# Two more MLP chunks kept, the second sequence's sums two chunks later, and a new order at the start of the last attention

### What is the reference?

```python
# x, ctx: (16, 128, 512) float32
x = x + attention(layernorm(x) @ w_qkv + b_qkv, causal-like mask) @ w_ao + b_ao      # 16 heads of 32
x = x + cross_attention(layernorm(x), ctx) @ w_co + b_co                             # 16 heads of 32
x = x + gelu(layernorm(x) @ w1 + b1) @ w2 + b2                                       # 512 -> 2048 -> 512
q, k, v = x @ Wq + bq, ctx @ Wk + bk, ctx @ Wv + bv                                  # 32 query heads of 16, 8 key heads
out = softmax(q k / 4 + mask) v @ Wo + bo + x
return (out - mean) / sqrt(var + 1e-6) * gamma + beta                                # the last norm
```

### What was edited?

Six chunks have room instead of four; TensorE still makes four ahead. The sums of the second sequence come two chunks after those of the first, so six of them, not four, are left when the first sequence's sum is complete, and they stand among the first steps of the last attention. The units from number 14 on are rounded four chunks later than before. The 4 KB of each partition that the two more chunks take are freed by the last norm's scale and shift, which are no longer loaded with the rows of the MLP but into the cross norm's place, by a load of 512 KB that stands in SyncE's queue behind unit 13 and ahead of the store of the last attention's keys. The orders of the four engines in the first tiles of the last attention are laid out anew.

```diff
@@ -49,6 +49,8 @@
 STAGES = 4
 RING = 6
 SPLIT_BEFORE_MLP = 2 * RING
+UNIT_AT_CHUNK = {n - SPLIT_BEFORE_MLP + (0 if n < SPLIT_BEFORE_MLP + 2 else 4): n
+                 for n in range(SPLIT_BEFORE_MLP, len(SPLIT_UNITS))}
 FIRST_PLAIN = 4
 PLAIN_RING = 5
 WARM_START = 24
@@ -59,7 +61,8 @@
 KEPT_BY_DVE = (7, 8, 9, 15, *range(16, 30))
 LAST_CROSS = TILES[CROSS] - 1
 VALUE_WIDTH = {SELF: 32, CROSS: 32, GROUPED: 48}
-H_RING = 4
+H_RING = 6
+HIDDEN_AHEAD = 4
 
 
 COLS = [("bk", CROSS, C), ("bk", SELF, C), ("bq", SELF, C), ("bq", CROSS, C), ("b1", MLP, M), ("bq", GROUPED, C),
@@ -76,8 +79,8 @@
     ROW_AT[_kind, _ph] = sum(n for _, _, n in ROWS[:len(ROW_AT)])
 NROWS = sum(n for _, _, n in ROWS)
 
-ROW_HOME = {("bo", GROUPED): ("bo", SELF)}
-ROWS_HELD = ROW_AT["bo", GROUPED]
+ROW_HOME = {("bo", GROUPED): ("bo", SELF), ("ln_s", GROUPED): ("ln_s", CROSS), ("ln_b", GROUPED): ("ln_b", CROSS)}
+ROWS_HELD = ROW_AT["ln_s", GROUPED]
 
 ROW_LOADS = [(SELF, "bv", None), (CROSS, "bv", None), (MLP, "ln_s", None)]
 
@@ -179,7 +182,7 @@
         rows_shifted = sem("rows_shifted")
         ctx_loaded = sem("ctx_loaded")
         rows_loaded = [sem(f"rows_loaded{i}") for i in range(len(ROW_LOADS))]
-        last_rows_loaded = sem("last_rows_loaded")
+        last_rows_loaded, last_scale_loaded = sem("last_rows_loaded"), sem("last_scale_loaded")
         mask_loaded = {ph: sem(f"mask_loaded{ph}") for ph in mask}
         unit_loaded = [sem(f"unit_loaded{i}") for i in range(STAGES)]
         plain_loaded = [sem(f"plain_loaded{i}") for i in range(FIRST_PLAIN + PLAIN_RING)]
@@ -405,6 +408,10 @@
                     load_plain(sp, n + 1)
 
 
+            sp.wait_ge(normed, ln_at(CROSS, B - 1) + 1)
+            at, home = ROW_AT["ln_s", GROUPED], ROW_AT["ln_s", CROSS]
+            sp.dma_start(rows[:, home:home + 2 * D],
+                         a["rows"][at:at + 2 * D].partition_broadcast(P)).then_inc(last_scale_loaded, 16)
             sp.wait_ge(kept["k"], count(("k", GROUPED, 0)))
             sp.dma_start(k_dram.rearrange("n c t -> c n t"), k_raw[:, :]).then_inc(keys_stored, 16)
 
@@ -503,8 +510,9 @@
             pool.wait_ge(last_rows_loaded, 16)
             add_bias(GROUPED, 0)
             divide(pool, nc.gpsimd.tensor_tensor, GROUPED, 0)
+            divide(pool, nc.gpsimd.tensor_tensor, GROUPED, 1)
             add_bias(GROUPED, 1)
-            for n in range(1, TILES[GROUPED] - 1):
+            for n in range(2, TILES[GROUPED] - 1):
                 divide(pool, nc.gpsimd.tensor_tensor, GROUPED, n)
             for b in range(B):
                 root(GROUPED, b)
@@ -648,14 +656,16 @@
 
             for m in range(M):
                 gelu(m)
-                if SPLIT_BEFORE_MLP + m < len(SPLIT):
-                    round_unit(act, SPLIT_BEFORE_MLP + m)
+                if m in UNIT_AT_CHUNK:
+                    round_unit(act, UNIT_AT_CHUNK[m])
             warm_table(ACT.Exp)
             keep_rows(GROUPED, 0)
             exponentials(GROUPED, 0)
             exponentials(GROUPED, 1)
+            exponentials(GROUPED, 2)
+            exponentials(GROUPED, 3)
             keep_rows(GROUPED, 1)
-            for n in range(2, 7):
+            for n in range(4, 7):
                 exponentials(GROUPED, n)
             keep_pair(act, nc.scalar.copy, 0)
             exponentials(GROUPED, 7)
@@ -994,8 +1004,10 @@
 
             for m in range(M):
                 hidden_parts(m)
-                if SPLIT_BEFORE_MLP + m - 2 < len(SPLIT):
-                    rest_of_unit(dve, SPLIT_BEFORE_MLP + m - 2)
+                if m < HIDDEN_AHEAD:
+                    rest_of_unit(dve, SPLIT_BEFORE_MLP - 2 + m)
+                elif m in UNIT_AT_CHUNK:
+                    rest_of_unit(dve, UNIT_AT_CHUNK[m])
             def add_hidden(b):
                 dve.wait_ge(bias_added, ln_at(MLP, b) + 1)
                 dve.wait_ge(*((first_sum_made, 1) if b == 0 else (chunk_used, M)))
@@ -1010,28 +1022,28 @@
             row_max(GROUPED, 0)
             row_max(GROUPED, 1)
             keep_queries(GROUPED, 1, 0)
-            add_hidden(1)
             keep_queries(GROUPED, 2, 0)
             reciprocals(GROUPED, 0)
             row_max(GROUPED, 2)
             row_max(GROUPED, 3)
+            add_hidden(1)
             keep_queries(GROUPED, 3, 0)
             keep_tile(0)
             reciprocals(GROUPED, 1)
+            row_max(GROUPED, 4)
+            reciprocals(GROUPED, 2)
+            row_max(GROUPED, 5)
             keep_queries(GROUPED, 0, 1)
-            reciprocals(GROUPED, 2)
-            row_max(GROUPED, 4)
-            row_max(GROUPED, 5)
+            keep_tile(1)
+            reciprocals(GROUPED, 3)
             keep_queries(GROUPED, 1, 1)
-            reciprocals(GROUPED, 3)
             keep_queries(GROUPED, 2, 1)
-            keep_tile(1)
+            row_max(GROUPED, 6)
+            keep_tile(2)
+            keep_queries(GROUPED, 3, 1)
             reciprocals(GROUPED, 4)
-            row_max(GROUPED, 6)
-            keep_queries(GROUPED, 3, 1)
             row_max(GROUPED, 7)
             reciprocals(GROUPED, 5)
-            keep_tile(2)
             keep_tile(3)
             reciprocals(GROUPED, 6)
             row_max(GROUPED, 8)
@@ -1068,7 +1080,7 @@
             divide(dve, nc.vector.tensor_tensor, GROUPED, TILES[GROUPED] - 1)
             moments(GROUPED, 0)
             keep_pair(dve, nc.vector.tensor_copy, 6)
-            dve.wait_ge(rows_loaded[2], 16)
+            dve.wait_ge(last_scale_loaded, 16)
             center(GROUPED, 0)
             normalise(GROUPED, 0)
             add_output(GROUPED, 1)
@@ -1405,40 +1417,44 @@
                     mm.then_inc(chunk_used, 1)
                 return mm
 
-            for m in range(H_RING):
+            late = H_RING - HIDDEN_AHEAD
+            for m in range(HIDDEN_AHEAD):
                 hidden_chunk(m)
             pe.wait_ge(o_kept, outputs_kept(CROSS, B - 1))
-            for m in range(M - H_RING):
-                for b in range(B):
-                    add_chunk(m, b)
-                hidden_chunk(m + H_RING)
-
-            for m in range(M - H_RING, M):
+            for m in range(M - HIDDEN_AHEAD):
+                add_chunk(m, 0)
+                if m >= late:
+                    add_chunk(m - late, 1)
+                hidden_chunk(m + HIDDEN_AHEAD)
+
+            for m in range(M - HIDDEN_AHEAD, M):
                 mm = add_chunk(m, 0)
             mm.then_inc(first_sum_made, 1)
+            add_chunk(M - 6, 1)
+            turn_rows(GROUPED, 0)
+            add_chunk(M - 5, 1)
+            queries(GROUPED, 0, 0)
             add_chunk(M - 4, 1)
-            turn_rows(GROUPED, 0)
-            add_chunk(M - 3, 1)
-            queries(GROUPED, 0, 0)
-            add_chunk(M - 2, 1)
             scores_grouped(0)
-            add_chunk(M - 1, 1)
             queries(GROUPED, 1, 0)
             queries(GROUPED, 2, 0)
+            add_chunk(M - 3, 1)
             scores_grouped(1)
+            add_chunk(M - 2, 1)
+            add_chunk(M - 1, 1)
+            turn_probs(GROUPED, 0)
+            queries(GROUPED, 3, 0)
             turn_rows(GROUPED, 1)
-            queries(GROUPED, 3, 0)
-            turn_probs(GROUPED, 0)
+            scores_grouped(2)
             queries(GROUPED, 0, 1)
-            scores_grouped(2)
+            turn_probs(GROUPED, 1)
             queries(GROUPED, 1, 1)
             queries(GROUPED, 2, 1)
-            turn_probs(GROUPED, 1)
             scores_grouped(3)
+            turn_probs(GROUPED, 2)
             queries(GROUPED, 3, 1)
-            turn_probs(GROUPED, 2)
+            turn_probs(GROUPED, 3)
             attend_grouped(0)
-            turn_probs(GROUPED, 3)
             scores_grouped(4)
             turn_probs(GROUPED, 4)
             attend_grouped(1)
```

### What did one profiled run look like?

The page is one execution under the profiler, slowest core; times in us unless marked ns, Lnnn a source line. Parts: engine busy times, 40 slices in busy tenths (PEclk is TensorE's granted clock), DMA queues, the critical chain, the costliest instruction groups (busy, mean ns, idle before and its releaser), DMA issues.

```text
span 180.2 us, 3915 instructions; the slowest of 8 cores (178.7 to 180.2 us)
## 1 busy us (share of the span) xinstructions
PE 163.9 (91%) x1304; PEld 129.5 (72%) x1304; DVE 129.1 (72%) x473; ACT 103.6 (57%) x343; POOL 53.3 (30%) x57
## 2 busy tenths in 40 slices
PE   6796998999999989895979999999999999999960
PEld 6686997876479449754859898998987787566520
DVE  0658559978556998777887565665941799999963
ACT  2047721987953447796472653636341599999600
POOL 3200000474370059463450000000002085666202
PEclk9999999999999999999999999999999999999996
DMA  5889999989980098000245669794000000000011
GB/s 145 239 284 290 305 279 248 284 292 331 326 262 24 4 175 317 34 4 0 72 163 133 249 205 264 223 293 185 4 0 2 0 0 4 4 0 4 2 58 58
DMA packets 8903, 25.95 MB, mean 144 GB/s; under 512 B 1076, under 2 KB 2868, under 8 KB 8628
## 3 DMA queue, kind: packets, MB, share of 16 engines
q1 hardware_dynamic: 8884, 25.72, 47.1%
HBM read 25.06 MB, written 0.66 MB: 143 GB/s over the span
## 4 chain that ended last, share of the span: by engine, by line
PE 62%; DVE 13%; DMA 7%; ACT 7%; issue 6%; POOL 3%; SPq 1%; POOLq 1%; DVEq 0%; ACTq 0%
PE ps L1110 43%; PE ps L1220 6%; DMA cols<-in_cols 5%; ACT t L553 4%; PE ps L1206 3%; DMA stage<-in_units 3%; DVE t L849 2%; PE ps L1274 2%; PE ps L1309 2%; PE ps L1188 2%; DVE ps L831 2%; PE ps L1244 2%; POOL t L345 2%; DVE w_lo L290 1%; PE ps L1095 1%
## 5 line engine op out<-in xcount | busy, mean ns | idle before, releaser
L553 ACT ACTIVATE t<-t,neg_max 128x128 f32<-128x128 f32 x128 | 49.6, 390 | 7.9 <-DVE neg_max L849 7.6
L345 POOL TENSOR_TENSOR t<-t,recip 128x512 f32<-128x512 f32 x30 | 31.0, 1039 | 57.7 <-DVE recip L733 55.4
L286 ACT CAST w_hi<-stage 128x1024 fp32r<-128x1024 f32 x22 | 22.7, 1047 | 16.1 <-DMA stage<-in_units 14.9
L1110 PE MATMUL ps<-xT_hi,w_hi 128*128 128x256 f32 x96 | 26.6, 283 | 1.3 <-ACT kT_cross L541 1.3
L290 DVE TENSOR_TENSOR w_lo<-stage,w_hi 128x1024 fp32r<-128x1024 f32 x22 | 26.6, 1219 | 1.2 <-ACT w_hi L286 1.2
L1110 PE MATMUL ps<-xT_hi,w_lo 128*128 128x256 f32 x96 | 26.5, 284 | 0.4 <-DVE w_lo L290 0.3
L1110 PE MATMUL ps<-xT_lo,w_hi 128*128 128x256 f32 x96 | 26.3, 284 | 0.0
L459 POOL TENSOR_TENSOR X<-X,rows 128x512 f32<-128x512 f32 x8 | 11.1, 1392 | 46.1 <-PE ps L1095 44.1
L553 ACT ACTIVATION_READ_ACCUMULATOR t<-t,neg_max 128x1 f32 x128 | 24.1, 188 | 0.0
L1220 PE MATMUL ps<-ident,t 128*128 128x128 f32 x124 | 18.9, 279 | 2.0 <-ACT pT L331 1.1
L1220 PEld LDWEIGHTS ps<-ident,t 128*128 128x128 f32 x124 | 13.9, 141 | 8.7 <-issue 4.5
(11 more groups left out here) (109 smaller groups left out, 285.2 us busy)
## 6 DMA issues: line engine op xcount, KB each, us to landing
stage<-in_units SPq DMA_DIRECT2D x22, 512.0 KB, 5.7
w_plain<-in_units SPq DMA_DIRECT2D x11, 512.0 KB, 6.6
k_blocks<-in_units SPq DMA_DIRECT2D x4, 512.0 KB, 13.1
rows<-in_rows SPq DMA_DIRECT2D x1, 1280.0 KB, 16.7
rows<-in_rows SPq DMA_DIRECT2D x1, 1024.0 KB, 17.6
rows<-in_rows SPq DMA_DIRECT2D x1, 576.0 KB, 7.7
z<-in_x SPq DMA_DIRECT2D x1, 512.0 KB, 4.6
t<-in_ctx SPq DMA_DIRECT2D x1, 512.0 KB, 6.7
```

The source lines that it names most:

```text
L286: nc.scalar.copy(w_hi[:, n % RING, :], stage[:, n % STAGES, :]).then_inc(unit_high, 1)
L345: multiply(tn, tn, recip[:, at % T_RING, :].unsqueeze(2).to_broadcast([P, QUAD, P]), ALU.mult).then_inc(probs_done, 1)
L553: ins = nc.scalar.activation(tn, tn, ACT.Exp, bias=neg_max[:, at % T_RING, i:i + 1], scale=-1.0, accum_out=sums[:, at % T_RING, i:i + 1])
L1110: mm = nc.tensor.matmul(dst, stationary[s], moving[m], start=first and n == 0, stop=last and n == len(passes) - 1)
```

### How fast was the old version?

| | before |
|---|---|
| time, median of 2 runs | 185.06 us (184.08 to 186.03) |
| the profiled execution: its own time | 182.15 us |
| its span, slowest core (all eight: 178.7 to 180.2) | 180.2 us |
| PE busy | 163.9 us (91%) |
| DVE busy | 129.1 us (72%) |
| ACT busy | 103.6 us (57%) |
| POOL busy | 53.3 us (30%) |
| DMA | 25.95 MB, mean 144 GB/s |

### What did the forecast say?

TensorE was taken to set the end from the MLP on. The terms 0.7 + 0.3 + 0.5 + 0.2 - 0.5 = 1.2 us were cut to 0.5 us for unseen slack, giving 185.6 us, range 183.4 to 187.4.

### Faster or slower?

Slower: a run takes 1.2% more time than it did.

The change makes the kernel slower: the ratio of the times is 1.0118 (95% interval 1.0078 to 1.0158), about 2.2 us of 184. The median of all 29 runs after is 188.29 us (184.36 to 200.9), that of all 26 runs of before 199.43 us; in 13 runs after and 15 of before some cores ran TensorE at a mean granted clock of 0.84 and set a time near 200 us, so these two medians can't be compared; without those runs they are 186.51 us (16 runs) and 183.68 us (11 runs), and the ratio leaves out, beside them, five runs after of 187.45 to 188.43 us and one of before of 186.03 us.

What follows compares the result with a forecast made beforehand.

Steps and rivals of the forecast that it cites:

- TensorE sets the end, and can win back only tenths: From the MLP on, TensorE hardly stands between 90 and 170 us; reordered matmuls can save only waits of 0.2 and 0.3 us.
- The gap at the start of the MLP: Start of MLP: second sequence's chunk 0 sums no longer fill TensorE's wait behind weight unit 12; gap grows about 0.7 us.
- 0.3 us for the load: Start of MLP: the new 512 KB load behind unit 13 may delay that unit and its GELU, 0 to 1 us.
- The wait for the copied rows: Last attention: four exponential tiles now precede ScalarE's copy, so TensorE reaches the queries needing it about 0.5 us too early.
- 0.2 us for one more change between kinds of matmul: On TensorE, one more switch between kinds of matmul costs some 0.2 us.
- 0.5 us of old waits gone: TensorE's existing waits shrink by at most 0.5 us, as ScalarE and VectorE get a lead.
- The sum of 1.2 us cut to 0.5 us: Whole kernel: terms sum to 1.2 us slower; only 0.5 us taken, as unseen slack may take up part.
- The rival that the later rounding of units would make the kernel faster: MLP: unit rounding waits for DMA and stops TensorE in unprofiled runs; later rounding removes this, 183.5 us; no separate chance given.

### Why the forecast had the side right and the size wrong

The main cause of the 2.2 us is that the change took work away from the places where it covered others' delays, on an engine with almost no slack. TensorE got the same matmuls and 2.2 us of new waits, and they reached the end: from the MLP's first matmul to the end of the span a core took 87.33 us before and 89.54 after, each in one profiled execution. The mean span of many timed cores at full clock grew by less, from 180.1 to 181.9 us.

**Last attention, 1.04 us.** ScalarE now does four tiles of exponentials before it copies the second sequence's rows, so TensorE waits 0.78 us for them, and 0.26 us later for row maxima. With the old order of the last attention put back alone, the stretch from the first sum's addition to the end fell from 46.51 to 44.11 us, of which 1.36 us are two sums that moved out of it: 1.04 us is the price of the order. With only the copy put behind the third tile, the 0.78 us wait went and the stretch fell to 45.99 us.

**Start of the MLP, 1.19 us.** The GELUs of chunks 1 and 2 stand behind weight units 12 and 13, which land late, and the second sequence's sums of chunks 0 and 1 no longer fill that time. With these two sums put back alone, the waits fell from 1.19 to 0.29 us. With the last norm's load sent ahead of unit 12 (and the old last order), they were 0.47 us, against 1.17 us with that order and the load where the change has it. So both are needed for most of it: taking away either one wins 0.7 to 0.9 us of some 1.2, and the two effects don't add up.

The forecast was 185.6 us, 0.3% above before; measured was 1.2% more, four times as much. Two things about the time itself are luck. The forecast was built on 185.06 us for the kernel before, a median of two runs, and later runs put that kernel at 183.68 us (median of the eleven not near 200 us); so 185.6 us lies near what the change took in its runs of 184.36 to 186.66 us although the step from before was missed by a factor of four. And the median of all 29 runs, 188.29 us, lies above the range, which ended at 187.4, because 13 of them took near 200 us; the middle of the other 16 is 186.51 us. What the runs can judge is the step from before. Piece by piece:

- "TensorE sets the end, and can win back only tenths": right. It won back nothing. The list of waits that this was read from also has a wait of 1.0 us at 91 us, which the forecast passed over; it stands ahead of the MLP and is the same in both kernels.
- The gap at the start of the MLP, forecast at 0.7 us because unit 12 lands late and the second sums of chunk 0 are gone, and 0.3 us for the load: 1.19 us in all. The sum is nearly right, its parts are not. The mean wait behind unit 12 is 0.45 us, that behind unit 13 is 0.74 us. For unit 13 the forecast had only the load, not the second sums of chunk 1, which are gone from in front of it too. The load's share is not 0.3 us: with it sent early 0.7 us of the waits go.
- The wait for the copied rows, forecast at 0.5 us: 0.78 us, the right mechanism. A second one behind it, 0.26 us for the maxima, was not forecast.
- 0.2 us for one more change between kinds of matmul: not seen. The two listed waits and the moved sums explain the last stretch to 0.01 us; as listed waits are somewhat too short, a tenth or two either way could hide in this.
- 0.5 us of old waits gone: wrong. The 0.3 us wait for GpSimd's division stayed, and the kernel before waited 0.02 us for low parts at the start of the MLP and 0.13 us in all of it, in the mean; there was almost nothing to lose.
- The sum of 1.2 us cut to 0.5 us "as part of it may be taken up by slack that I don't see": this is the step that failed most. On the core that the forecast was read from, TensorE was busy in all of 11 of the 15 stretches of 5 us from 95 to 170 us, and in 4.72 to 4.90 us of the other four; a wait on such an engine has nothing to vanish into. Without that cut and the 0.5 us won back, the same terms give 1.7 us, against 2.2 measured.
- The rival that the later rounding of units would make the kernel faster, 183.5 us: it didn't. But the later rounding seems not to be worthless: with the load moved alone, in the old order of rounding, the old kernel took 45.28 us for the MLP; with the six chunks, the later rounding and the two sums back it took 41.94 + 1.36 = 43.30 us with the same load. Together they repaired what the load, needed to make room for them, had cost, and were worth nothing above before's 43.23 us. No run has the later rounding by itself, so its share of this is argued.

What stays open: the slowest cores. Of 216 timed cores of the changed kernel with a mean granted clock of 0.96 or more 19 took 184.0 to 186.6 us, where the middle one took 181.7 us; of 84 of the kernel before and 110 of the variants none took more than 182.9 us, save in the variant with the load moved alone, where 3 of 18 took 183.1 to 184.6. The time of a run is that of its slowest core, so these cores are part of why the times grew by 2.2 us and the mean span by 1.8. Two ways to such a core are on record in the profile after. Core 7 (186.1 us) had a granted clock of 0.66 from 85 to 90 us, ahead of all that is explained here. Core 2 (183.2 us) waited 2.82 us at the start of the MLP, 2.3 us of it behind unit 13. No run was made to see whether the change has a part in the first.

### What carries over to other kernels?

When an order is changed on an engine that hardly ever stands, list for each moved piece what it covered in its old place, and price the new gap in full: here it didn't shrink on its way to the end. Before buffers are freed by moving a load, look at what stands behind it in its queue: a load of 512 KB among weights that are used on landing cost the old kernel 2 us in the MLP. Sent two units earlier, where it landed 1.4 to 2.8 us after the MLP's first matmul, about when the next unit is sent (2.2 us), it delayed nothing at the start. Whether it was free there is open: the mean span says so (179.95 against 180.02 us), the MLP stretch of four cores does not (44.17 against 43.23 us). And look for waits before making room: the kernel before had 0.13 us of waits for low parts in the whole MLP, so room for two more chunks had next to nothing to win.

### What did the runs show that I had not expected?

The load delays the unit behind it in the same queue by 2.4 us and the unit in front by 0.3 us at most likely, less than the spread between cores. Its place in the queue decided what it cost; its size was not varied. And the waits depend on TensorE's clock. With the last attention's old order in the changed kernel, four cores of one execution had a granted clock of 1.00 from 95 to 125 us and waited 0.61, 1.09, 1.29 and 1.68 us for low parts; the other four had 0.81 there, a mean between the 1.2 and 2.4 GHz levels, and three of them did not wait at all, one 0.46 us. Two of the lists, of core 2 (full clock) and core 0:

```profile
PE ps L1119 <- DVE hT_lo L727: 1.7, 1, 1.7
```

```profile
PE ps L1119 <- DVE hT_lo L727: 0.5, 1, 0.5
```

A slower TensorE reaches each chunk later and so hides most of what other engines do late, and a profile at the low clock shows these causes badly. It doesn't hide all: with the load moved alone one such core still waited 1.1 us. The clock itself costs more than the waits: on a core at 0.81 with the load sent ahead of unit 12 the changed kernel's MLP stretch took 46.47 us without a wait, and on a core at full clock, with the late load and the two second sums put back, 41.44 us without a wait for the same matmuls in a slightly different order. The rows of these two cores (window, us, busy of PE, PEld, DVE, ACT, POOL, then PEclk, DMA share, GB/s):

```profile
95.00:115.00 20.00, 19.31 (x112) 17.23 (x111) 14.55 (x28) 10.16 (x17) 4.38 (x3) 0.81 0.58 191
115.00:135.00 20.00, 20.00 (x116) 18.36 (x115) 13.25 (x24) 8.79 (x12) 0.00 (x0) 0.81 0.73 237
```

```profile
95.00:115.00 20.00, 20.00 (x136) 18.45 (x136) 14.69 (x27) 9.89 (x15) 0.00 (x0) 1.00 0.86 229
115.00:135.00 20.00, 19.82 (x122) 17.26 (x120) 10.90 (x19) 9.12 (x14) 0.40 (x1) 1.00 0.44 143
```
